# A three-layer graph attention kernel: softmax weights divided in the turned layout, one-hots kept in DRAM

### What is the reference?

```python
def _gat(x, src, dst, W, a_src, a_dst, b, concat):
    n = x.shape[0]
    h_, c_ = a_src.shape
    h = (x @ W).reshape(n, h_, c_)
    e = (h * a_src).sum(-1)[src] + (h * a_dst).sum(-1)[dst]
    e = jnp.where(e > 0, e, 0.2 * e)
    m = jax.ops.segment_max(e, dst, num_segments=n)
    w = jnp.exp(e - m[dst])
    denom = jax.ops.segment_sum(w, dst, num_segments=n)
    alpha = w / (denom[dst] + 1e-16)
    out = jax.ops.segment_sum(h[src] * alpha[:, :, None], dst, num_segments=n)
    out = out.reshape(n, h_ * c_) if concat else out.mean(axis=1)
    return out + b
...
h = elu(_gat(x, src, dst, W1, as1, ad1, b1, True) + x @ s1W + s1b)     # 128 -> 4 heads x 64
h = elu(_gat(h, src, dst, W2, as2, ad2, b2, True) + h @ s2W + s2b)     # 256 -> 4 heads x 64
h = elu(_gat(h, src, dst, W3, as3, ad3, b3, False) + h @ s3W + s3b)    # 256 -> mean of 6 heads x 128
return layernorm(x + h)     # 3125 nodes, 53125 edges sorted by dst, float32
```

### What does the change do?

The edge weights are divided by their sums while they still lie in the turned layout, along the row: two more scans (multiply-add and multiply-max, with a second mask of ones inside a segment) give each edge its denominator, then a guard, a reciprocal and a product give the final weights, which TensorE turns back. The window product L2164 now reads the turned weights from PSUM instead of a copy in SBUF. The matmuls that summed the weights per window and per node go, and so do VectorE's work between them, the one-hot for it (L2006) and the division of the head outputs; in layer three the heads add up in PSUM. Edges that count twice get ln 2 added to their score instead of a factor. The score, the segment maximum and the exponential cover 224 columns where they covered 128 or 176, and the mask loads are twice as wide. The one-hots (three tiles of up to 378 or 384 columns by 128 partitions) are built only in layer one; SyncE stores them to DRAM, and in layers two and three loads them from there, for block B+2 behind the row store of block B-1. TensorE waits for all three tiles of a block before it spreads that block's node scores.

```diff
...
+    def windows_here(eng, B, built):
+        if B < BLKS:
+            eng.wait_ge(lsem(built), B + 1)
+        else:
+            eng.wait_ge(lsem(f"windows_in{B % 2}"), 48 * len(range(BLKS + (B + BLKS) % 2, B + 1, 2)))
...
             l, i = placed(B)
             if B >= 2:
-                sp.wait_ge(lsem("exponents"), B - 1)
-            sp.dma_start(mask[B % 2][0:6 * groups(i) * l.H, :], wide(mask_d[i * TB:i * TB + 6 * groups(i), :], 1, [6 * groups(i), l.H, RUN + 1])).then_inc(lsem(f"mask{B % 2}"), 16)
+                sp.wait_ge(lsem("denominators"), B - 1)
+            sp.dma_start(mask[B % 2][0:6 * groups(i) * l.H, :], wide(mask_d[i * TB:i * TB + 6 * groups(i), :], 1, [6 * groups(i), l.H, MW])).then_inc(lsem(f"mask{B % 2}"), 16)
+
+        def parts_of(B):
+            flat = lambda a: a.rearrange("p t w -> p (t w)")
+            return ((flat(gt[B % 2]), TB * PW, P), (flat(oh[B % 2]), TB * PW, P), (flat(oht[B % 2]), GB * P, GR))
+
+        def keep_windows(B):
+            sp.wait_ge(lsem("node_windows"), B + 1)
+            sp.wait_ge(lsem("onehots"), B + 1)
+            sp.wait_ge(lsem("windows_built"), B + 1)
+            for k, (tile, width, rows) in enumerate(parts_of(B)):
+                sp.dma_start(windows_d[B, k, 0:rows, 0:width], tile).then_inc(lsem(f"windows_kept{B % 2}"), 16)
+
+        def load_windows(B):
+            if B >= TOTAL:
+                return
+            i = B % BLKS
+            if B == BLKS:
+                sp.wait_ge(lsem("windows_kept0"), 48 * 13)
+                sp.wait_ge(lsem("windows_kept1"), 48 * 12)
+            sp.wait_ge(lsem("d_windows"), B - 1)
+            sp.wait_ge(lsem("expanded"), B - 1)
+            sp.wait_ge(lsem("weighted"), GROUPS0[B - 1])
+            for k, (tile, width, rows) in enumerate(parts_of(B)):
+                sp.dma_start(tile, windows_d[i, k, 0:rows, 0:width]).then_inc(lsem(f"windows_in{B % 2}"), 16)
...
-                load_locals(B + 2)
-            if i != BLKS - 2:
+                load_windows(B + 1)
+                load_windows(B + 2)
+            elif i < BLKS - 2 and B >= BLKS:
+                load_windows(B + 2)
+            if B < BLKS:
                 load_locals(B + 3)
+                if B < BLKS - 2:
+                    keep_windows(B + 2)
...
         def spread_windows(B):
             l, i = placed(B)
-            pe.wait_ge(lsem("node_windows"), B + 1)
+            windows_here(pe, B, "node_windows")
...
         def turn_weights(B):
             l, i = placed(B)
-            pe.wait_ge(lsem("weights_T"), B + 1)
+            pe.wait_ge(lsem("alphas"), B + 1)
             HT = 6 * groups(i) * l.H
-            nc.tensor.transpose(ps[4][:, 128:128 + HT], wT[0:HT, :], ident[0:HT, 0:HT]).then_inc(lsem("weights_back"), 1)
-
-        def window_sums(B):
-            l, i = placed(B)
-            pe.wait_ge(lsem("weights"), B + 1)
-            for g in range(groups(i)):
-                last = nc.tensor.matmul(ps[3][0:GR, 256 + g * 6 * l.H:256 + (g + 1) * 6 * l.H],
-                                        lhsT=oh[B % 2].rearrange("p t w -> p (t w)")[:, g * GR:(g + 1) * GR],
-                                        rhs=wE[B % 2][:, g * 6 * l.H:(g + 1) * 6 * l.H], start=True, stop=True)
-            last.then_inc(lsem("window_weights"), 1)
-
-        def node_sums(B):
-            l, i = placed(B)
-            pe.wait_ge(lsem("window_totals"), B + 1)
-            for g in range(groups(i)):
-                last = nc.tensor.matmul(ps[4][0:NODES, 256:256 + l.H], lhsT=gm[B % 2][:, g, :], rhs=dd[:, g * l.H:(g + 1) * l.H],
-                                        start=g == 0, stop=g == groups(i) - 1)
-            last.then_inc(lsem("denominators"), 1)
+            nc.tensor.transpose(ps[4][:, 128:128 + HT], alpha[0:HT, :], ident[0:HT, 0:HT]).then_inc(lsem("weights_back"), 1)
 
         def aggregate(B, p):
             l, i = placed(B)
                 pe.wait_ge(lsem("late_weights"), 16 * 9)
                 pe.wait_ge(sem("score_weights0"), 48)
             sums = sums_of(l, B)
+            if B:
+                pe.wait_ge(lsem("combined"), B)
+            o = 0 if s < 2 else 384
+            for d in range(l.ND):
+                nc.tensor.matmul(ps[5][0:n, o:o + l.OUT], lhsT=xT[:, d, i * NODES:i * NODES + n], rhs=sWt[s][:, d, :],
+                                 start=d == 0, stop=s == 2 and d == l.ND - 1)
             pe.wait_ge(lsem("evacuated"), PAIRS0[B + 1])
             pe.wait_ge(lsem("col_added"), added(B + 1, 0))
-            if B:
-                pe.wait_ge(lsem("combined"), B)
...
             for h in range(l.H):
-                z, o = (ps[5], h * l.C) if s < 2 or h < 3 else (ps[6], (h - 3) * l.C)
+                o = h * l.C if s < 2 else 0
                 for d in range(l.ND):
-                    nc.tensor.matmul(z[0:n, o:o + l.C], lhsT=sums[:, d * l.H + h, 0:n], rhs=Wt[s][:, d, h * l.C:(h + 1) * l.C],
-                                     start=d == 0, stop=d == l.ND - 1)
-            o = 256 if s < 2 else 384
-            for d in range(l.ND):
-                last = nc.tensor.matmul(ps[5][0:n, o:o + l.OUT], lhsT=xT[:, d, i * NODES:i * NODES + n], rhs=sWt[s][:, d, :],
-                                        start=d == 0, stop=d == l.ND - 1)
+                    last = nc.tensor.matmul(ps[5][0:n, o:o + l.C], lhsT=sums[:, d * l.H + h, 0:n], rhs=Wt[s][:, d, h * l.C:(h + 1) * l.C],
+                                            start=s == 2 and h == 0 and d == 0, stop=d == l.ND - 1 and h == l.H - 1)
             last.then_inc(lsem("heads_done"), 1)
...
     def build_windows(v, B, part):
         i = B % BLKS
+        if part == 0 and B >= 2:
+            v.wait_ge(lsem(f"windows_kept{B % 2}"), 48 * (B // 2))
         if part == 0:
             v.scalar_tensor_tensor(out=gt[B % 2], in0=wide(baseB[0:NODES, i * TB:(i + 1) * TB], 2, [NODES, TB, PW]), scalar=ncol[0:NODES, :],
                                    in1=wide(neg21[0:NODES, :], 1, [NODES, TB, PW]), op0=ALU.subtract, op1=ALU.is_equal).then_inc(lsem("node_windows"), 1)
         elif part == 1:
+            if B >= 2:
+                v.wait_ge(lsem("weighted"), GROUPS0[B - 1])
             v.tensor_tensor(oh[B % 2], wide(iotaF[:, 0:PW], 1, [P, TB, PW]), wide(dloc[:, i * TB:(i + 1) * TB], 2, [P, TB, PW]),
                             ALU.is_equal).then_inc(lsem("onehots"), 1)
-        elif part == 2:
+        else:
             v.wait_ge(lsem(f"locals{B % 2}"), 16 * GB * (B // 2 + 1))
             v.tensor_scalar(oht[B % 2], dlb[B % 2], colw[0:GR, :], None, ALU.is_equal).then_inc(lsem("windows_built"), 1)
-        else:
-            v.tensor_tensor(gm[B % 2], wide(iotaF[0:GR, 0:NODES], 1, [GR, GB, NODES]), wide(basew[:, i * GB:(i + 1) * GB], 2, [GR, GB, NODES]),
-                            ALU.is_equal).then_inc(lsem("node_onehots"), 1)
...
-        v.tensor_scalar(mR[:, :, 1:RUN], ne, -BIG, None, ALU.mult).then_inc(sem("dve_made"), 1)
+        v.tensor_scalar(mR[:, :, 1:RUN], ne, -BIG, None, ALU.mult)
+        v.tensor_scalar(mR[:, :, RUN + 2:MW - 1], ne, -1.0, 1.0, ALU.mult, ALU.add).then_inc(sem("dve_made"), 1)
...
                 eng.wait_ge(lsem("col_added"), added(B0, p0))
...
-            v.wait_ge(lsem("score_sum"), B + 1)
-            v.scalar_tensor_tensor(out=scores_of(l)[:, l.H:l.H + HT], in0=sc0[:, 0:HT], scalar=SLOPE, in1=sc0[:, 0:HT],
-                                   op0=ALU.mult, op1=ALU.max).then_inc(lsem("scored"), 1)
+            v.wait_ge(lsem("score_sum"), 2 * B + 1)
+            v.scalar_tensor_tensor(out=sc0[:, 0:HT], in0=sc0[:, 0:HT], scalar=SLOPE, in1=sc0[:, 0:HT],
+                                   op0=ALU.mult, op1=ALU.max).then_inc(lsem("score_sum"), 1)
+            v.wait_ge(lsem("score_sum"), 2 * B + 2)
+            v.tensor_tensor(scores_of(l)[:, l.H:l.H + HT].rearrange("p (t h) -> p t h", h=l.H), sc0[:, 0:HT].rearrange("p (t h) -> p t h", h=l.H),
+                            wide(again[:, i * TB:i * TB + T], 2, [P, T, l.H]), ALU.add).then_inc(lsem("scored"), 1)
...
-            v.tensor_tensor_scan(mseg[0:HT, RUN - 1:EXT - 1:-1], mask[B % 2][0:HT, RUN:EXT:-1], fsc[0:HT, RUN - 1:EXT - 1:-1], 0.0,
+            v.tensor_tensor_scan(mseg[0:HT, ::-1], mask[B % 2][0:HT, RUN:0:-1], fsc[0:HT, ::-1], 0.0,
                                  ALU.add, ALU.max).then_inc(lsem("segmax"), 1)
             v.wait_ge(lsem("segmax"), B + 1)
-            v.tensor_tensor(expo[0:HT, :], turned[:, EXT:EXT + P], mseg[0:HT, EXT:EXT + P], ALU.subtract).then_inc(lsem("exponents"), 1)
-
...
+
+        def alphas(B):
+            l, i = placed(B)
+            HT = 6 * groups(i) * l.H
+            own = slice(EXT, EXT + P)
+            within = mask[B % 2][0:HT, RUN + 1:MW]
+            v.wait_ge(lsem("weights_T"), B + 1)
+            v.tensor_tensor_scan(fsc[0:HT, :], within[:, 0:RUN], wT[0:HT, :], 0.0, ALU.mult, ALU.add).then_inc(lsem("summed_forward"), 1)
+            v.wait_ge(lsem("summed_forward"), B + 1)
```

(119 more changed lines are left out.)

15 lines of the change are left out of this document (3 added, 12 removed).

### Where does the old version spend its time?

The page is one execution under the profiler, slowest core; times in us unless marked ns, Lnnn a source line. Parts: engine busy times, 40 slices in busy tenths (PEclk is TensorE's granted clock), DMA queues, the critical chain, the costliest instruction groups (busy, mean ns, idle before and its releaser), DMA issues.

```text
span 1897.5 us, 25865 instructions
## 1 busy us (share of the span) xinstructions
PE 1343.4 (71%) x8562; PEld 1283.6 (68%) x8562; DVE 853.3 (45%) x2607; ACT 352.1 (19%) x1049; POOL 1334.9 (70%) x1349
## 2 busy tenths in 40 slices
PE   6477777777777647777777777745777777777776
PEld 5376766677777547777777767745676777777776
DVE  2644433444444324434444434323555555555554
ACT  2011111111111101111111111111222222222223
POOL 2777777777777177777777777627777777777770
PEclk9985555555555558888888888876888888888887
DMA  2522222222222144444444444324444444444440
GB/s 97 151 62 70 70 70 70 71 70 71 70 69 70 48 111 114 120 121 121 120 123 121 118 123 120 104 58 115 111 118 119 119 121 120 120 120 121 120 113 6
DMA packets 113600, 187.65 MB, mean 99 GB/s; under 512 B 25977, under 2 KB 76336, under 8 KB 113448
## 3 DMA queue, kind: packets, MB, share of 16 engines
q0 software_dynamic: 56752, 148.07, 29.8%
q1 hardware_dynamic: 55624, 35.86, 6.3%
q10 hardware_dynamic: 1082, 1.99, 0.3%
HBM read 175.39 MB, written 10.86 MB: 98 GB/s over the span
## 4 chain that ended last, share of the span: by engine, by line
POOL 47%; PE 20%; issue 17%; DMA 7%; DVE 5%; DVEq 2%; ACT 1%; ACTq 0%; POOLq 0%; SPq 0%
POOL mem L1610 47%; PE ps L1888 10%; DMA mem<-feats,mem 5%; PE ps L1906 3%; DVEq L2273 1%; PE ps L1876 1%; DVE mem L2164 1%; DMA feats<-mem 1%; PE ps L1844 1%; DMA mem<-in_x 1%; PE ps L1852 1%; PE ps L1910 1%; PE ps L1793 1%; ACT mem L1700 1%; PE ps L1931 1%
## 5 line engine op out<-in xcount | busy, mean ns | idle before, releaser
L1610 POOL DMA_INDIRECT mem<-feats,mem x1320 | 1320.8, 1001 | 490.4 <-issue 386.1
L1888 PE MATMUL ps<-mem 128*128 128x128 f32 x4400 | 799.3, 342 | 0.0
L1888 PEld LDWEIGHTS ps<-mem 128*128 128x128 f32 x4400 | 727.3, 249 | 5.9
L1700 ACT ACTIVATE mem<-ps 128x80 f32 (+5 forms) x660 | 203.2, 308 | 1029.4 <-PE ps L1888 1020.9
L1852 PE MATMUL ps<-mem 128*72 128x48 f32 (+2 forms) x150 | 36.3, 339 | 409.9 <-DVE mem L2133 409.9
L1852 PEld LDWEIGHTS ps<-mem 128*72 128x72 f32 (+2 forms) x150 | 24.8, 222 | 426.2 <-DVE mem L2133 426.1
L1906 PE MATMUL ps<-mem 128*128 128x64 f32 (+3 forms) x1200 | 163.4, 296 | 6.8 <-DVE mem L2221 3.7
L1906 PEld LDWEIGHTS ps<-mem 128*128 128x128 f32 (+1 forms) x1200 | 160.4, 213 | 7.3 <-issue 7.2
L2164 DVE TENSOR_TENSOR mem<-mem 128x504 f32<-128x504 f32 (+1 forms) x222 | 163.4, 766 | 2.6
L2130 DVE TENSOR_TENSOR mem<-mem,ps 128x72 f32<-128x72 f32 (+2 forms) x75 | 18.0, 240 | 300.0 <-DMA mem<-feats,mem 295.9
L2193 DVE TENSOR_TENSOR mem<-mem,ps 128x4 f32 (+2 forms) x585 | 96.6, 165 | 115.6 <-ACT mem L1700 112.7
(11 more groups left out here) (167 smaller groups left out, 1200.6 us busy)
## 6 DMA issues: line engine op xcount, KB each, us to landing
mem<-feats,mem POOLq DMA_INDIRECT x1320
mem<-dloc_d SPq DMA_DIRECT2D x225, 63.0 KB
feats<-mem SPq DMA_DIRECT2D x24, 131.0 KB
feats<-mem SPq DMA_DIRECT2D x24, 130.0 KB
mem<-mask_d SPq DMA_DIRECT2D x49, 63.3 KB
mem<-mask_d SPq DMA_DIRECT2D x24, 94.9 KB
feats<-mem SPq DMA_DIRECT2D x5, 322.3 KB
mem<-in_x ACTq DMA_DIRECT2D x5, 312.5 KB
```

The source lines that it names most:

```text
L1610: pool.indirect_dma_start(out=rows[:, t, :], out_offset=None, in_=feats[l.number], in_offset=bass.IndirectOffsetOnAxis(ap=idx[:, i * TB + ...
L1700: nc.scalar.activation(o.rearrange("p (d h) w -> p d h w", h=l.H), i_, ACT.Copy).then_inc(lsem("evacuated"), 1)
L1888: last = nc.tensor.matmul(z[:, d * ZW:(d + 1) * ZW], lhsT=rows[:, 2 * p + k, d * P:(d + 1) * P], rhs=wide_weights(l, B, 2 * p + k), start= ...
```

### How long did it take before?

| what | before |
| --- | --- |
| median time | 1896.64 us |
| profiled execution: its own time / its span | 1899.32 us / 1897.5 us |
| GpSimd busy (1349 instructions) | 1334.9 us, 70% |
| TensorE matmul busy | 1343.4 us, 71% |
| VectorE busy | 853.3 us, 45% |
| ScalarE busy | 352.1 us, 19% |
| GpSimd's gather in the chain that ended last | 47% of the span |
| moved by DMA | 187.65 MB, mean 99 GB/s |
| window 190 to 620 us (layer one): GpSimd, VectorE busy | 326.57 us, 179.54 us |
| window 720 to 1200 us (layer two): GpSimd, VectorE busy | 367.46 us, 196.12 us |
| window 1300 to 1800 us (layer three): GpSimd, VectorE busy | 385.73 us, 282.21 us |

### What happened to the run time?

Run time went up by 3.3%.

The changed kernel takes 1961.34 us (median of 10 runs, 1951.56 to 1973.13), against 1897.99 us for the kernel before in the same comparison (10 runs). The ratio is 1.0333, with a 95% interval of 1.0304 to 1.0361: 3.3% slower.

The account below looks back on a forecast made before the run. The prediction took GpSimd's back-to-back gathers to bound the kernel where the change acts. It summed 1896.6 - 32 (gathers) - 6 (layer ends) + 8 (late one-hot loads) = 1867 us, range 1835 to 1895.

Parts of the forecast that it names:

- GpSimd bounds the kernel where the change acts: Gathers follow one another with 0.30 us of issue between; TensorE waits for their rows; the change alters no gather count.
- Shorter gathers, minus 32 us: Window product reading one operand from PSUM, with less VectorE work, removes under half of slow gathers' 72 us: minus 32 us.
- Ends of layers, minus 6 us: At layer ends, sums per window and node go and the division chain shortens, but scans join it: minus 6 us.
- Late loads, plus 8 us: Layer two: one-hot loads behind a row store stall TensorE 7 us a block; slack and removed matmuls leave plus 8 us.
- the strongest way to the other side: Layer two: stall lowers TensorE's clock, some 3 us more a block, near 1930 us; any slowdown over 0.2% given 0.11.
- VectorE's saved building: On VectorE, one-hots built in one layer instead of three; counted within the minus 32 us for gathers, not sized separately.

### Why was the prediction wrong?

The main cause of the slowdown is the place of the one-hots' loads in SyncE's queue, in layer two alone. They stood behind the row store of the block before, which waits for that row's scores near the end of the block, and so they landed after TensorE wanted them, some 6 us late in each layer-two block. With only these loads moved ahead of the store, the kernel took 1852.27 us instead of 1961.34 us, and it was 2.5% faster than before the change instead of 3.3% slower. The prediction was 1867 us, between 1835 and 1895 us.

- **GpSimd bounds the kernel where the change acts.** True of the kernel before and of layers one and three after, and no longer of layer two: there GpSimd waits 102.1 us for TensorE to free row buffers, where it was 2.1 us before. And since it is done with its gathers well ahead of TensorE, it waits 74.07 us for the end of the layer, where it was 38.66 us. A bound that holds in the profile before need not hold behind the change.

- **Shorter gathers, minus 32 us.** Right in mechanism, and a little short in size. The gathers took 1280.2 us instead of 1320.8 us in sum, 40.6 us less. That the product of one-hots and weights was at fault, by reading two operands from SBUF, is shown: with its weights copied back to SBUF, in the kernel with the loads in time, the mean gather rose from 972 to 999 ns and the time by 32 us. The product is nearly the whole of it: the 162 gathers that overlapped with it took 1174 ns on average before, 37.0 us in sum above the median of 946 ns, and after the change 164 of them took 945 ns. The other gathers stood 35.1 us above the median before and 31.6 us after, so the one-hots and the scaling of heads that VectorE no longer does, which the prediction counted too, brought little. On this the Trainium skill, in "GPSIMD Engine Reference", section "Specifications", states that GpSimd's access to SBUF is shared with VectorE and contended by VectorE instructions with two SBUF inputs. These runs agree, with 1.37 us for a gather beside such a product and 0.95 us for one beside the product that reads PSUM.

- **Ends of layers, minus 6 us.** Somewhat short, and unimportant: with the loads in time, 33 us pass from the last block's scores to the end of the span, where it was 44 us before, and the gap to the first gather of layer three is 38.30 us where it was 38.66 us.

- **Late loads, plus 8 us.** This is the step that failed. The prediction saw that TensorE would stand still for the one-hots some 7 us a block, and charged 0.3 us a block for it, because TensorE's wait for gathered rows (5.5 us a block, its slack) and the removed matmuls would cover nearly all of it. (The 150 that it calls groups of waits are matmuls; the wait comes once a block, and the 5.5 us hold.) The length was about right, 6.0 us a block in layer two and at most 7.5 us. The cost was wrong: a layer-two block took 27.8 us where it took 23.4 us, and 22.6 us with the loads in time. So the lateness cost 5.3 us a block, 109 us in the whole time (1961.34 less 1852.27). Set against the kernel with the loads in time, TensorE's time in a block grew by about 6.0 us of stall, shrank by 4.7 us of slack that did pay for it, and grew by two things that were charged at nothing (the four add up to some 0.6 us more than 5.3, as a smaller wait went and the ends of matmuls are modelled in the records):
  - TensorE's clock, 3.0 us a block. Behind the stand-still the same sixteen matmuls took 3.76 us instead of 2.02 us, at a granted clock of 0.50, the lower of the two levels, 1.2 and 2.4 GHz. Over 21 layer-two blocks the mean granted clock was 0.71, where it was 0.84 with the loads in time, and the same 2436 matmuls took 400.01 us instead of 336.49 us. With 28 idle matmuls filling the wait (6.42 us), and the loads as late as before, the block came down to 24.5 us and the kernel to 1898.60 us. So about 63 of the 109 us are the clock and 46 the lateness itself. The prediction named the clock as the strongest way to the other side and priced it well, at 3 us a block and a time near 1930 us, which is 63 us above its forecast, but it took it for unlikely. The Trainium skill describes the pattern in "TensorE: Matmul & The Clock Gate", section "HAM oscillation": a wait for a DMA in every round of a loop makes every round start at the low clock. The trace agrees, with 1.44 us for the six matmuls right behind the wait and 0.72 us for them without it. The low clock cost time only where TensorE set the pace: layer one ran at a mean granted clock of 0.54 before and after, and its blocks took 23.1 and 23.3 us.
  - The wait for the final weights, 1.6 us a block more. The weight chain grew by two scans, 0.62 and 0.52 us, and a reciprocal of 0.95 us, and it starts from the scores that TensorE spreads behind the stall. TensorE waited for its end 44.9 us in 21 layer-two blocks, 2.1 us each, and 11.2 us with the loads in time. The chain is no cause by itself: with the one-hots built in each layer and the chain as changed, the kernel took 1854.96 us, and TensorE's wait for the scores, its slack, was still 5.6 us a block (117.4 us in 21).

- **One store of the one-hots for three layers.** The prediction counted VectorE's saved building as part of the gain. It was worth little: built in every layer 1854.96 us, loaded in time 1852.27 us, ranges 1853.67 to 1856.45 and 1851.10 to 1854.43 us. All the loss of the change lay in the half that brought almost nothing.

What stays open is how much a late load alone would cost the old arithmetic, with its shorter chain, and what makes the gathers slow that do not lie beside the product; neither was tried.

### What carries over to other kernels?

When work on an engine is replaced by a load, look at what stands ahead of that load in its in-order queue: here a store that waits for the end of the same block made a load with a whole block to spare arrive too late, and moving two lines was worth 109 us. A stall that recurs in every block was not paid here by slack of about its own length, since TensorE came out of it at a granted clock of 0.50 and then waited longer for the weights: count the matmuls behind a stall at the low level too, and the waits that move behind it. Where GpSimd issues gathers without a pause, let VectorE's large products read one operand from PSUM; the copy to SBUF that looks harmless cost 32 us here.

### What was unexpected of the hardware?

- A reciprocal on VectorE of 128 columns took 951 ns on average (75 of them 71.3 us), and the product of the same width beside it 0.29 us.
- A float32 matmul of 128x128 stands as two instructions in the records: 60 as 120 in 13.56 us, 28 as 56 in 6.42 us.
- Useless matmuls in a wait made the whole kernel faster by 63 us (1961.34 to 1898.60 us), as TensorE kept its clock (a mean of 0.93 in layer two instead of 0.71).
- The window product took 1.26 us for two of 504 columns, whether the weights lay in PSUM or in SBUF.
